# Causal mask of the second attention: mask products on TensorE replaced by GpSimd selects on the exponentials

### What is the reference?

```python
def _L1_attn_ref(x, w_qkv, w_out, b_out):
    ...
    logits = jnp.einsum('bhqd,bhkd->bhqk', q, k) * scale
    mask = jnp.tril(jnp.ones((T, T), dtype=x.dtype))
    logits = logits + (1.0 - mask)[None, None, :, :] * (-1e10)
    attn = jax.nn.softmax(logits, axis=-1)
    out = jnp.einsum('bhqk,bhkd->bhqd', attn, v)
    ...
    return jnp.einsum('btd,de->bte', out, w_out) + b_out
x = _layernorm(x + _L1_attn_ref(x, ...), axis=-1)
```

### What does the change do?

The second pass no longer adds the mask; its tile `mask_t` is gone from the weights. ScalarE takes the exponentials of future elements too. GpSimd then overwrites them with zeros, in place in SBUF, by one `affine_select` for each key tile: two heads x 128 columns, the diagonal block alone. That is four selects a slot, in three calls with a semaphore step each. `products` waits for these (`cut`) and no longer for the exponentials alone. GpSimd's order is: the maxima of the next slot, then the cut of kind 2 of the slot before, then the cuts of kinds 0 and 1 of this slot. The first pass keeps its mask.

```diff
+        cut = s.sem(f"{tag}_cut")
...
-            for slot in range(SLOTS):
+
+            def split_max(slot):
...
+            def cut_future(slot, k):
+                pool.wait_ge(exped, 6 * slot + 2 * k + 2)
+                for tile in range(TT):
+                    kind, at = PLACE[tile]
+                    if kind == k:
+                        block_of = probs[:, slot % 4, 2 * k:2 * k + 2, at:at + P]
+                        last = pool.affine_select(block_of, block_of, [[0, 2], [1, P]], ALU.is_ge, 0.0, base=0,
+                                                  channel_multiplier=-1)
+                last.then_inc(cut, 1)
+
+            split_max(0)
+            for slot in range(SLOTS):
+                if slot + 1 < SLOTS:
+                    split_max(slot + 1)
+                if slot:
+                    cut_future(slot - 1, 2)
+                cut_future(slot, 0)
+                cut_future(slot, 1)
+            cut_future(SLOTS - 1, 2)
...
-                        pe.matmul(PS[:, 4 + (2 * k + j) % 3, at:at + T - tile * P], k_str[head, slot, bass.ts(tile, P)],
-                                  q_max[head, slot % 2, tile * P:T], start=(at == 0), stop=False, skip_group_check=True)
-                for tile in tiles:
-                    at = PLACE[tile][1]
-                    for j in range(2):
-                        mm = pe.matmul(PS[:, 4 + (2 * k + j) % 3, at:at + P], C["ident_bf"], W["mask_t"],
-                                       start=False, stop=True, skip_group_check=True)
+                        mm = pe.matmul(PS[:, 4 + (2 * k + j) % 3, at:at + T - tile * P], k_str[head, slot, bass.ts(tile, P)],
+                                  q_max[head, slot % 2, tile * P:T], start=(at == 0), stop=True, skip_group_check=True)
...
             def products(p, tile):
                 if tile == 0:
-                    pe.wait_ge(exped, 6 * (2 * p + 2))
+                    pe.wait_ge(cut, 3 * (2 * p + 2))
...
-    h.add("mask_t", np.ascontiguousarray(mask.T).astype(bf))
```

### What does the profiler show before the change?

One profiled execution on the slowest core, in us unless ns is written; L12 is line 12 of the kernel. 1 busy time (PEld: TensorE's weight loads), 2 busy tenths in 40 slices (PEclk: granted clock), 3 DMA queues, 4 the chain that ended last, 5 costly groups with the idle time before them and its releaser, 6 DMA issues. The chain is left out here.

```text
span 678.5 us, 9402 instructions; the slowest of 8 cores (669.3 to 678.5 us)
## 1 busy us (share of the span) xinstructions
PE 556.6 (82%) x3428; PEld 233.5 (34%) x3428; DVE 419.8 (62%) x698; ACT 375.1 (55%) x639; POOL 169.2 (25%) x166
## 2 busy tenths in 40 slices
PE   4756666828798888898999986899988897899986
PEld 2101111315333334343444431122212445644664
DVE  4998998854438862553454458899921566355642
ACT  3999999923333553324522221688865576446624
POOL 4977785400111110000100010010000364036310
PEclk9999996968897999999999995799966999998887
DMA  9400007153943000000850004000000020002000
GB/s 251 152 0 1 1 0 217 32 171 78 297 139 94 1 1 1 0 1 0 305 171 0 0 14 150 1 1 1 1 1 1 1 63 1 1 16 47 2 1 15
DMA packets 12574, 37.90 MB, mean 56 GB/s; under 512 B 1456, under 2 KB 7856, under 8 KB 12016
## 3 DMA queue, kind: packets, MB, share of 16 engines
q1 hardware_dynamic: 11120, 33.11, 15.4%
q10 hardware_dynamic: 640, 2.10, 1.5%
q0 software_dynamic: 768, 2.10, 1.3%
HBM read 27.60 MB, written 7.60 MB: 52 GB/s over the span
## 5 line engine op out<-in xcount | busy, mean ns | idle before, releaser
L1384 POOL TENSOR_TENSOR a_dmg<-a_d_pad 128x1856 f32<-128x1856 f32 (+3 forms) x24 | 91.4, 3833 | 31.1 <-PE PS L1484 22.7
L1114 ACT ACTIVATE a_probs<-PS 128x512 f32<-128x512 f32 x128 | 67.1, 606 | 32.8 <-PE PS L1019 32.2
L1673 DVE SCALAR_TENSOR_TENSOR a_bond<-a_a_pad,a_pos,PS 128x464 f32<-128x464 f32 (+3 forms) x128 | 83.0, 714 | 0.2
L1174 DVE TENSOR_REDUCE a_mx<-PS 128x2 f32<-128x1024 f32 x64 | 74.2, 1218 | 5.0 <-PE PS L1008 4.9
L453 ACT ACTIVATE m_silu<-PS 128x512 f32<-128x512 f32 x43 | 25.5, 597 | 65.8 <-PE PS L392 65.8
L1571 ACT ACTIVATE a_dmg<-a_dmg,w_a 128x1856 f32<-128x1856 f32 (+3 forms) x32 | 61.2, 1913 | 0.2 <-DVE a_dmg L1686 0.2
L537 DVE TENSOR_TENSOR m_prod<-m_silu,PS 128x512 f32<-128x512 f32 x43 | 29.5, 687 | 51.0 <-ACT m_silu L453 35.4
L1564 ACT ACTIVATE a_bond<-a_bond 128x1856 f32<-128x1856 f32 (+3 forms) x32 | 58.3, 1822 | 1.9 <-DVE a_bond L1673 1.9
L1484 PE MATMUL PS<-a_dmg,w_a_later 128*32 128x464 f32 (+3 forms) x256 | 35.1, 621 | 22.7 <-ACT a_dmg L1571 22.5
L1484 PE MATMUL PS<-a_bond,w_a_later 128*32 128x464 f32 (+3 forms) x256 | 35.7, 630 | 19.6 <-ACT a_bond L1564 19.5
L392 PE MATMUL PS<-X,w_m 128*128 128x512 f32 x86 | 45.4, 610 | 1.7 <-ACT m_silu L453 1.7
(11 more groups left out here) (348 smaller groups left out, 967.7 us busy)
## 6 DMA issues: line engine op xcount, KB each, us to landing
w_f<-f_f_dram SPq DMA_DIRECT2D x1, 5453.0 KB, 23.0
w_m<-m_f_dram SPq DMA_DIRECT2D x1, 4640.0 KB, 18.1
scratch<-a_probs SPq DMA_DIRECT2D x8, 512.0 KB, 3.4
w_m<-m_f_dram SPq DMA_DIRECT2D x1, 2692.5 KB, 18.5
a_band<-scratch SPq DMA_DIRECT2D x8, 256.0 KB, 5.8
a_band<-scratch ACTq DMA_DIRECT2D x8, 256.0 KB, 6.6
f_v_even<-f_v POOLq DMA_DIRECT2D x16, 128.0 KB, 2.3
a_q_str<-strip_scratch SPq DMA_DIRECT2D x2, 768.0 KB, 5.0
```

The source lines that it names most:

```text
L1114: act.activation(probs[:, step % RING, j, :], PS[:, 4 + v % 3, :], ACT.Exp).then_inc(exped, 1)
L1174: dve.tensor_reduce(mx[:, g % 2, tt, 2 * pr:2 * pr + 2], PS[:, bank:bank + 2, :], AX, ALU.max, negate=True).then_inc(maxed, 1)
L1384: pool.tensor_tensor(dmg[:, n % RING, :, t0:], later, own, ALU.subtract).then_inc(dmg_in, 1)
L1673: m = dve.scalar_tensor_tensor(bond[:, n % RING, c, t0:], a_pad[:, g, d + t0:d + T], pos[:, d:d + 1], PS[:, OWN_A, t0:], ALU.add, ALU.subt ...
```

### What were the times without the change?

| what | before |
|---|---|
| time, median of 3 runs | 681.27 us (680.22 to 700.22) |
| profiled execution, its own time | 680.29 us |
| span of its slowest core (core 5) | 678.5 us (cores 669.3 to 678.5) |
| whole span, busy: PE / DVE / ACT / POOL | 556.6 / 419.8 / 375.1 / 169.2 us |
| 215 to 255 us, most of this stage, busy: PE / DVE / ACT / POOL | 34.6 / 31.2 / 23.0 / 5.4 of 40 us |
| granted TensorE clock in 220 to 235 us | 1.00 |

### Faster or slower?

Run time went up by 1.5%.

| | before | after |
|---|---|---|
| median time, 6 runs each | 684.89 us | 694.38 us |
| ratio of after to before, 95% interval | | 1.0154, 1.0104 to 1.0203 |
| profiled execution, its own time | 680.29 us | 691.99 us |
| spans of its 8 cores | 669.3 to 678.5 us | 670.1 to 690.3 us |

The kernel became about 1.5% slower; 679 us and a gain of 0.4% had been forecast. The medians hold runs in which the cores of one die ran at a lower clock than the others; the ratio leaves those out.

A forecast was written before the change was run, and what follows sets the result against it. TensorE, nearly always busy, with VectorE close behind, was taken to bound the stage, mask products on the path. 5 to 6 us off less 2.5 to 3.5 us back gave about 2.5 us gained: 679 us, range 673.5 to 686 us.

The forecast's parts named there:

- Removing the mask products takes 5 to 6 us off: Changed stage: dropping 64 mask products, 8.2 us busy, about 1 us a slot, shortens it by 5 to 6 us.
- The wait of the exponentials: Changed stage: exponentials sat idle 24.5 us, nearly all of it until a mask product ended.
- A select of 256 elements takes 0.55 us: GpSimd, four selects a slot: 0.55 us each, half of a 512-element operation's 1.09 us; 2.2 us a slot.
- the strongest way forecast for a loss: Selects of 1.5 us or more set the stage's pace, about 700 us; slower by over 2% had chance 0.08.
- Waiting for the selects gives 2.5 to 3.5 us back, 0.6 us of it at the end: The last cut holds the products 0.6 to 0.9 us, three times in the loop, and 0.6 us at the end.
- the 1.9 to 2.9 us that were left for it: Loop part of the wait for selects: the last cut holds the products 0.6 to 0.9 us, three times.
- The sum of this stage is the change of the kernel: Whole kernel: about 2.5 us gained in the changed stage, 0.4%, giving 679 us; no term for later stages.

### Why was the prediction wrong?

**The main cause.** The kernel took 1.0154 times as long (1.0104 to 1.0203), because two costs outweighed a true gain. One lies in the changed stage: the last select ran beside a two-operand subtraction of VectorE and took 3.59 us in place of 0.41, so the stage ended 1.7 us later on average instead of earlier. The other, the larger, lies in the fourth attention, whose code is the same: its mean rose from 127.6 us to 132.1 and 133.5 us in two traces, with four of 16 cores at 142.2 us, because its opening met the fall of TensorE's clock to the lower level some 2 us earlier in its work. With a delay of 1.2 us behind the changed stage, and the change itself left as it is, that attention took 127.8 us and the ratio fell to 1.0052 (1.0004 to 1.0101).

**Removing the mask products takes 5 to 6 us off: right in kind, too large.** With neither masks nor selects the time from the first to the last exponential fell from 41.1 to 37.3 us, so the removal is worth 3.8 us. Why not more was not tested. In those 37.3 us TensorE was busy for 30.0 and VectorE for 29.5, so neither is alone the limit, and TensorE's granted clock was at the lower level for 10.9 us of them instead of 8.9 us before. The wait of the exponentials, which the forecast put down to the mask products, mostly stayed: between the first and the last of them 16.0 us were idle in the changed kernel, now up to score products, and 18.1 us before.

**A select of 256 elements takes 0.55 us: near.** It took 0.41 us undisturbed. GpSimd had room for 32 of them, and the strongest way forecast for a loss, selects of 1.5 us that starve TensorE throughout, did not come about.

**Waiting for the selects gives 2.5 to 3.5 us back, 0.6 us of it at the end: this step failed.** In the loop the selects cost 1.4 us (38.7 us for the exponentials against 37.3 without selects), less than the 1.9 to 2.9 us that were left for it. At the end they cost 4.3 us: from the last exponential to the end of the stage 15.5 us instead of 11.2. The forecast priced the last select alone and did not look at what VectorE does at that moment. The trace before had it: a subtraction of two SBUF operands of 128x3072, 3.36 us, stood across the end of the exponentials and cost nothing, as no one waited for GpSimd. After the change the select started 0.03 us behind that subtraction and ended 0.26 us after it. When the subtraction was made to wait for the last select, the select took 0.41 us, the tail 11.5 us, and the stage 69.4 us instead of 72.4, or 1.3 us less than before the change. The Trainium skill, page "SBUF — State Buffer", section "Who interferes with whom", says that a VectorE instruction with two SBUF inputs contends with a GpSimd instruction that reads SBUF, that the second to start is blocked until the first is done, and that a reduction does not contend. This case's trace agrees: 3.59 us beside the subtraction, 0.41 us beside the reduction that ran just before it.

**The sum of this stage is the change of the kernel: this step failed by more.** The forecast put the change of all later stages at nothing, without a reason. The second and third feed-forward and the third attention did stay as they were, within 0.3 us. The fourth attention did not. There TensorE's clock falls in the opening, from 2.4 to 1.2 GHz (granted 1.00 and 0.50), and stays at the lower level for 24 to 58 us; how long depends on where in the work the fall hits. On six cores of three kernels, one of them without any select, it fell 8.26 to 8.28 us after the opening and the stage took 142.2 us each time; on eight cores of two other kernels it fell at 9.92 to 9.97 us and the stage took 124.7 us each time. The change moved most cores from about 10 us to about 8 us. An earlier fall is dearer in the mean: over all traces 132.4 us on the 28 cores where it came before 9 us, 128.1 us on the 30 cores where it came 9.0 to 10.6 us after the opening. It is not on every core: at 8.08 us the stage took 126.2 us, and at 10.2 us, on one core of the kernel with the delay, 140.7 us.

The moments in the trace of the changed kernel fit a shift at the end of the changed stage. On seven of 8 cores before and five of 8 after, 157.0 us pass from the beginning of the last low stretch of the clock there to the fall in the fourth attention. That stretch begins some 11.4 us before the end of the stage in the kernel before and some 13.5 us before it in the changed one: 157.0 - 11.4 - 135.66 = 9.9 us before, 157.0 - 13.5 - 135.44 = 8.1 us after, where 135.66 and 135.44 us are the stages between. With the delay of 1.2 us, though, 160.4 us passed on seven of 8 cores, and the fall came at 160.4 - 13.5 - 136.66 = 10.2 us, later in the stage's work and not 1.2 us earlier. So the delay did move the fall to where it was harmless on most cores, but its direction does not follow from the delay alone.

**What stays open.** What sets those 157.0 or 160.4 us was not tried. Nor is it shown that the blocked select alone made the shift: with the block removed the fourth attention still had a mean of 131.7 us, with falls from 7.8 to 12.0 us after the opening, so that repair by itself did not bring the later stage back. The reverse test, a delay of 1.7 us in the kernel before, lengthened the fourth attention by 2.4 us on the six cores whose granted clock was not held at 0.81 for some 100 us on the way, less than the change did. Part of the difference between the slowest cores of the two traces is their own: 142.2 against 130.3 us in the fourth attention, but 135.3 against 143.2 us in the last feed-forward, where two cores of the kernel before, and none of the changed one's first trace, had a granted clock of 0.81 for 65 and 74 us.

### What carries over to other kernels?

Before work goes to an idle GpSimd, look at what VectorE runs at the moment when someone will wait for it: a long VectorE instruction with two SBUF operands that was harmless becomes a wait on the critical path, and one semaphore wait that puts the long instruction second can take it away. A gain of a few microseconds in one stage should be read stage by stage and on all cores, because a later stage with waits can return more than that as its opening meets a change of TensorE's clock at another point. A small delay ahead of that stage can tell such a shift from a true after-effect of the change, when the trace is asked to which moment the change of the clock then moved.

### What was not expected of the hardware?

- A GpSimd select of 128x256 f32 took 0.41 us alone and 3.59 us when it started 0.03 us after a VectorE subtraction of two SBUF operands; beside a VectorE reduction of one operand it took 0.41 us.
- In unchanged code, a fall of the clock 8.27 us after a stage's opening instead of 8.08 us went with a stage of 142.2 instead of 126.2 us, on six cores in four traces of three kernels.
- Six TensorE products added, 1.2 us, made a later stage 4 to 6 us shorter in the mean of 8 cores.
